# Relative-position products of 32 rows, split by a copy and a difference, in a two-block attention kernel with the order of its first stages changed

### Which function is being tuned?

```python
# block 0: queries, keys and values go through a depthwise 3x3 and a norm over 16 channels
qkv = x @ w_qkv.T + b_qkv
q = layer_norm(dwconv3x3(q, w_pool_q), g_q, b_q)      # k and v likewise
# both blocks: scores with relative positions, by row (h) and by column (w)
attn = einsum('bqc,bkc->bqk', qf * scale, kf)
rel_h = einsum('bhwc,hkc->bhwk', r_q, Rh)             # Rh = rel_pos_h[h - k + 15]
rel_w = einsum('bhwc,wkc->bhwk', r_q, Rw)
attn = attn + rel_h[..., :, None] + rel_w[..., None, :]
o = softmax(attn) @ vf                                # block 0: + ori_q
x = x + (o @ w_proj + b_proj)
# block 1: plain q, k, v; the low-rank products u @ facts @ FacTv are added to q and v
```

### What was edited?

Before, the products of the image's rows have 64 result rows (zeros twice, the values twice), and those of its columns are added onto the first 32. The copy rounds all 64 rows, and one operation multiplies that by -1 or 0 for each partition and adds the sums. After it, both products have 32 result rows (16 for the image's rows, 16 for its columns); ScalarE copies these to 32 partitions, and VectorE writes sum minus copy to the 32 behind. The one-hot constants are laid out to match. GpSimd makes two window copies for each block where it made four.

The order of work is changed as well. The variance and reciprocal deviation of A come ahead of other work on TensorE and ScalarE, and `high(A)` ahead of the statistics of B. The nine taps of C are run as 2, 3 and 4 inside stage 0, where 2 were ahead of it. The key copy of stage 0 goes to ScalarE. The next stage's query copy goes ahead of the last exponential. Both score pairs go ahead of the second pair by key. The first low-rank product moves to stage 0, with two warm-up matmuls left out, and the value tokens are copied behind the maxima of stage 1.

```diff
-        rel_w = sb("rel_w", [128, 4, SIDE, 64], F32R)
+        rel_w = sb("rel_w", [128, 4, SIDE, 32], F32R)
...
-        turn_ps, group_ps, v_ps = {C: bank[5], E: bank[7]}, bank[4][0:HALF], bank[7]
+        turn_ps, group_ps, v_ps = {C: bank[7], E: bank[7]}, bank[4][0:HALF], bank[7]
...
-            return r2[PARITY[r], 2 * g:2 * g + 2, :]
+            return r2[64 * r + 32 * low:64 * r + 32 * low + 32, 2 * g:2 * g + 2, :]
...
-            return ring_bank(g, 2 + r)[0:64, :].rearrange("p (n j) -> p j n", j=2)
-        lora_ps = bank[7][0:HALF, 0:2 * DIM].rearrange("p (t n) -> p t n", t=2)
+            return ring_bank(g, 2 + r)[0:32, :].rearrange("p (n j) -> p j n", j=2)
+        lora_ps = bank[5][0:HALF, 0:2 * DIM].rearrange("p (t n) -> p t n", t=2)
...
+            def move_k(b, g):                       # ScalarE
+                act.wait_ge(picked[b], 2 * g + 2)
+                act.activation(k2[:, 2 * g:2 * g + 2, :], ring_bank(g, 1)[:, :].rearrange("p (j n) -> p j n", j=2),
+                               ACT.Copy).then_inc(moved_k[b], 1)
...
-                move_q(b, s)
+                if s == 0:
+                    move_q(b, s)
...
                 rel_high(b, s, 1)
+                if late_k(b, s):
+                    move_k(b, s)
...
                     exponentials(b, 4 * g + 2)
+                if s < HG - 1:
+                    move_q(b, s + 1)
+                if g >= 0:
                     exponentials(b, 4 * g + 3)
...
-            v_tap_matrices(5, TAPS)
+            v_tap_matrices(5, 7)
+            tile_rstd(A)
+            v_tap_matrices(7, TAPS)
             copy_lora()
             pad_tile(2)
-            tile_rstd(A)
             pad_tile(3)
+            high(A)
             tile_stats(B)
             pad_tile(4)
-            high(A)
             tile_rstd(B)
...
-                dve.scalar_tensor_tensor(out=dst, in0=dst.bitcast(F32), scalar=vec[PARITY[r], MASK:MASK + 1],
-                                         in1=unit_rel_src(g, r), op0=ALU.mult, op1=ALU.add).then_inc(rel_l[b], 1)
+                dve.tensor_tensor(unit_rel_dst(g, r, 1), unit_rel_src(g, r), unit_rel_dst(g, r, 0).bitcast(F32),
+                                  ALU.subtract).then_inc(rel_l[b], 1)
...
-                if late_k(b, s):
-                    move_k(b, s)
...
-            stage(0, 1, {1: lambda: normalise(D), 2: low_d_and_v})
+            stage(0, 1, {0: lambda: add_lora(0), 1: lambda: normalise(D), 2: lambda: low(D)})
+            v_to_tokens()
...
-                        pe.matmul(out[r][0:64, y], rel_w[rows, 2 * b, SIDE - 1 - y, 0:64], heads[r][:, y],
-                                  start=True, stop=False, skip_group_check=True)
+                        pe.matmul(out[r][0:32, y], rel_w[rows, 2 * b, SIDE - 1 - y, :], heads[r][:, y],
+                                  start=(y == 0), stop=False, skip_group_check=True)
...
                 score_pair(b, s, 0)
+                score_pair(b, s, 1)
                 if g >= 0:
                     pair_by_key(b, g, 1)
...
-                score_pair(b, s, 1)
...
             lora_first()
+            variance(A)
             project(0, 2, C, w0)
-            variance(A)
...
             variance(B)
-            convolve(C, 1, 0, 2)
...
                 variance(C)
                 centre_tile(D)
+                lora_second(0)
...
                 variance(D)
-                warm_up(1, bank[5])
-            stage(0, 0, {0: lambda: convolve(C, 1, 2, 5), 4: lambda: convolve(C, 1, 5, TAPS), 6: c_and_d, 7: lambda: warm_up(1, bank[5])})
-            stage(0, 1, {1: d_variance, 3: lambda: turn(C), 4: lambda: lora_second(0), 6: lambda: lora_second(1)})
+            stage(0, 0, {0: lambda: convolve(C, 1, 0, 2), 4: lambda: convolve(C, 1, 2, 5), 5: lambda: convolve(C, 1, 5, TAPS), 6: c_and_d})
+            stage(0, 1, {1: d_variance, 3: lambda: turn(C), 4: lambda: lora_second(1)})
```

More of the change, by code:

```diff
@@ L246, in attention_blocks, with unit_rel_dst @@
         n_padded = {t: i + 1 for i, t in enumerate(order0)}
-        def unit_rel_dst(g, r):
-            return r2[PARITY[r], 2 * g:2 * g + 2, :]
+        def unit_rel_dst(g, r, low):
+            return r2[64 * r + 32 * low:64 * r + 32 * low + 32, 2 * g:2 * g + 2, :]
         def late_k(b, s):
@@ L284, in _ @@
             pool.memset(pad[:], 0.0).then_inc(zeroed, 1)
-            pool.memset(rel_w[:, 0::2, :, 0:32].bitcast(F32), 0.0).then_inc(rel_zeroed, 1)
+            pool.memset(rel_w[:, 0::2, :, 16:32].bitcast(F32), 0.0)
+            pool.memset(rel_w[:, 1::2, :, 0:16].bitcast(F32), 0.0).then_inc(rel_zeroed, 1)
             pool.memset(pick[:].bitcast(F32), 0.0).then_inc(zeroed, 1)
@@ L308, in windows @@
                     src = bass.AP(row.tensor, row.offset, [list(row.ap[0]), [1, SIDE], [1, SIDE]])
-                    first = 32 if k % 2 == 0 else 0
-                    for c in (first, first + 16):
-                        pool.tensor_copy(rel_w[:, k, :, c:c + 16], src).then_inc(rel_set, 1)
+                    first = 16 * (k % 2)
+                    pool.tensor_copy(rel_w[:, k, :, first:first + 16], src).then_inc(rel_set, 1)
             windows(0)
@@ L331, in convolve_pool @@
                         pool.tensor_tensor(acc, acc, tap, ALU.add).then_inc(p_sum, 1)
-            pool.wait_ge(rel_set, 4)
+            pool.wait_ge(rel_set, 2)
             pool.wait_ge(padded, n_padded[D])
@@ L376, in move_q @@
                                ACT.Copy).then_inc(moved_q[b], 1)
+            def move_k(b, g):
+                act.wait_ge(picked[b], 2 * g + 2)
+                act.activation(k2[:, 2 * g:2 * g + 2, :], ring_bank(g, 1)[:, :].rearrange("p (j n) -> p j n", j=2),
+                               ACT.Copy).then_inc(moved_k[b], 1)
             def rel_high(b, g, r):
                 act.wait_ge(rel_done[b], 2 * g + r + 1)
-                act.activation(unit_rel_dst(g, r), unit_rel_src(g, r), ACT.Copy).then_inc(rel_h[b], 1)
+                act.activation(unit_rel_dst(g, r, 0), unit_rel_src(g, r), ACT.Copy).then_inc(rel_h[b], 1)
             def copy_maxima(b, g):
@@ L577, in rel_low @@
             def rel_low(b, g, r):
-                dst = unit_rel_dst(g, r)
                 dve.wait_ge(rel_h[b], 2 * g + r + 1)
-                dve.scalar_tensor_tensor(out=dst, in0=dst.bitcast(F32), scalar=vec[PARITY[r], MASK:MASK + 1],
-                                         in1=unit_rel_src(g, r), op0=ALU.mult, op1=ALU.add).then_inc(rel_l[b], 1)
+                dve.tensor_tensor(unit_rel_dst(g, r, 1), unit_rel_src(g, r), unit_rel_dst(g, r, 0).bitcast(F32),
+                                  ALU.subtract).then_inc(rel_l[b], 1)
             def maximum(b, h):
@@ L796, in centre_tile @@
                     pe.wait_ge(p_sum, 2 * TAPS - D_SPLIT)
-                    pe.wait_ge(w1_set, 2)
+                    pe.wait_ge(v_set[0], 1)
                     parts = [conv_p[0:64, 1, :]]
@@ L806, in turn @@
                 if t == C:
-                    pe.wait_ge(full_set, n_cen[B])
+                    pe.wait_ge(full_set, n_cen[D])
                 for q in range(QT):
@@ L846, in rel_units @@
                 if g == 0:
-                    pe.wait_ge(rel_set, 4 * b + 4)
+                    pe.wait_ge(rel_set, 2 * b + 2)
                 ring_free(b, g, 2)
@@ L855, in rel_units @@
                     for r, rows in enumerate(PARITY):
-                        pe.matmul(out[r][0:64, y], rel_w[rows, 2 * b, SIDE - 1 - y, 0:64], heads[r][:, y],
-                                  start=True, stop=False, skip_group_check=True)
+                        pe.matmul(out[r][0:32, y], rel_w[rows, 2 * b, SIDE - 1 - y, :], heads[r][:, y],
+                                  start=(y == 0), stop=False, skip_group_check=True)
                 for x in range(SIDE):
                     for r, rows in enumerate(PARITY):
-                        mm = pe.matmul(out[r][0:32, :, x], rel_w[rows, 2 * b + 1, SIDE - 1 - x, 0:32], heads[r][:, :, x],
+                        mm = pe.matmul(out[r][0:32, :, x], rel_w[rows, 2 * b + 1, SIDE - 1 - x, :], heads[r][:, :, x],
                                        start=False, stop=True, skip_group_check=True)
@@ L916, in weigh @@
                 pe.wait_ge(v_set[b], 1 if b == 0 and g < HG - 1 else 2)
+                if b == 0 and g == 0:
+                    pe.wait_ge(w1_set, 2)
                 if b == 1 and g == 0:
@@ L1057, in lora_second @@
                 if k == 0:
-                    pe.wait_ge(full_set, n_cen[D])
+                    pe.wait_ge(full_set, n_cen[B])
                 else:
@@ L1137, in shape_constants @@
     for k in range(SIDE):
[L1138 to L1141, removed]
+        for first in range(0, 128, 32):
+            hots[first + k] = t // SIDE == k
+            hots[first + SIDE + k] = t % SIDE == k
     hot = np.zeros((128, 2, 128), np.float32)
```

### What does the profiler show before the change?

How to read it: one execution, slowest core, us unless ns; L and a number is a source line. 1 busy time by engine, 2 the same in 40 slices (tenths; PEclk the granted TensorE clock), 3 DMA queues, 4 the chain that set the end, 5 groups by cost and what they waited for, 6 DMA issues and landing times.

```text
span 101.9 us, 2475 instructions
## 1 busy us (share of the span) xinstructions
PE 91.3 (90%) x1019; PEld 64.2 (63%) x1019; DVE 57.2 (56%) x119; ACT 50.5 (50%) x118; POOL 31.7 (31%) x47
## 2 busy tenths in 40 slices
PE   6779999998699999999699997998799898969990
PEld 2248854886578688655565463894686875846540
DVE  3469996667996896517601055344695665630130
ACT  5016996725065961667556222326037448546720
POOL 7949613999999995000000000000000000000000
PEclk9999999999999999669999999999999999999999
DMA  1999200000000000000000000000000000000002
GB/s 54 330 282 313 66 0 0 0 6 0 3 0 10 0 0 6 3 0 0 0 6 0 0 0 0 0 6 0 0 6 0 0 6 0 0 0 6 0 0 77
DMA packets 2254, 3.02 MB, mean 30 GB/s; under 512 B 370, under 2 KB 1795, under 8 KB 2243
## 3 DMA queue, kind: packets, MB, share of 16 engines
q1 hardware_dynamic: 1346, 1.44, 5.1%
q10 hardware_dynamic: 752, 1.29, 4.2%
q0 software_dynamic: 144, 0.13, 0.5%
HBM read 2.66 MB, written 0.20 MB: 28 GB/s over the span
## 4 chain that ended last, share of the span: by engine, by line
PE 67%; DVE 19%; ACT 6%; DMA 3%; issue 2%
PE bank L935 8%; DVE mx L588 8%; DVE r L581 7%; PE bank L758 7%; PE bank L909 7%; PE bank L856 6%; PE bank L769 6%; PE bank L878 5%; PE bank L923 5%; PE bank L860 3%; PE bank L839 3%; DMA x<-x_t 3%; ACT r L380 3%; PE bank L782 2%; PE bank L743 2%; PE bank L800 2%
## 5 line engine op out<-in xcount | busy, mean ns | idle before, releaser
L588 DVE TENSOR_REDUCE mx<-bank 128x2 fp32r<-128x512 f32 x24 | 15.1, 683 | 5.7 <-PE bank L878 5.7
L390 ACT ACTIVATE pt<-bank 128x512 f32<-128x512 f32 x24 | 13.0, 594 | 7.7 <-PE bank L909 7.6
L581 DVE SCALAR_TENSOR_TENSOR r<-r,vec,bank 64x512 fp32r<-64x512 f32 x12 | 8.9, 743 | 7.2 <-ACT r L380 7.0
L743 PE MATMUL bank<-warm 128*128 128x512 bf16 x33 | 10.3, 435 | 1.0 <-POOL warm L283 1.0
L380 ACT ACTIVATE r<-bank 64x512 fp32r<-64x512 f32 x12 | 7.1, 591 | 7.2 <-PE bank L860 7.0
L328 POOL TENSOR_SCALAR tap_p<-pad,vec 64x256 f32<-64x256 f32 (+1 forms) x11 | 10.4, 942 | 0.0
L758 PE MATMUL bank<-xn,w 96*128 96x256 f32 (+1 forms) x40 | 8.4, 393 | 1.1 <-DVE xn L561 1.1
L878 PE MATMUL bank<-k,q 64*128 64x256 f32 x48 | 7.0, 314 | 2.4 <-DVE r L581 1.8
L909 PE MATMUL bank<-q,k 64*128 64x256 f32 x48 | 8.2, 320 | 1.1 <-ACT mt L386 0.9
L769 PE MATMUL bank<-pad,taps_m 128*128 128x256 f32 x36 | 8.5, 379 | 0.0
L878 PEld LDWEIGHTS bank<-k,q 64*128 64x128 f32 x48 | 4.7, 189 | 5.8 <-DVE r L581 4.6
(11 more groups left out here) (107 smaller groups left out, 174.5 us busy)
## 6 DMA issues: line engine op xcount, KB each, us to landing
wp<-w_proj ACTq DMA_DIRECT2D x1, 576.0 KB, 7.8
w<-w_qkv SPq DMA_DIRECT2D x1, 432.0 KB, 8.0
w<-w_qkv SPq DMA_DIRECT2D x1, 288.0 KB, 4.7
cst<-consts ACTq DMA_DIRECT2D x1, 256.0 KB, 4.8
x<-x_t SPq DMA_DIRECT2D x1, 192.0 KB, 3.0
wpq<-w_proj_q ACTq DMA_DIRECT2D x1, 192.0 KB, 8.0
out_t<-x SPq DMA_DIRECT2D x2, 96.0 KB, 1.8
w<-w_qkv SPq DMA_DIRECT2D x1, 144.0 KB, 4.7
```

Source lines behind the costliest of these rows:

```text
L390: act.activation(pt[:, h, :, :], key_banks[h % 2][:, :].rearrange("p (k n) -> p k n", k=QT), ACT.Exp).then_inc(exped[b], 1)
L581: dve.scalar_tensor_tensor(out=dst, in0=dst.bitcast(F32), scalar=vec[PARITY[r], MASK:MASK + 1], in1=unit_rel_src(g, r), op0=ALU.mult, op1= ...
L588: dve.tensor_reduce(mx[:, h // 4, :, 64 * (h % 2) + h % 4 // 2], ring_bank(h // 4, 4 + h % 4)[:, :].rearrange("p (q n) -> p q n", q=QT), A ...
L743: pe.matmul(to[:, :], warm[:], warm_again, start=True, stop=True)
```

### How fast was the old version?

| what | value |
|---|---|
| time, median of 2 runs | 103.05 us (102.3 to 103.81) |
| profiled execution: its time, its span | 103.73 us, 101.9 us |
| PE busy (share of the span) | 91.3 us (90%) |
| DVE busy | 57.2 us (56%) |
| ACT busy | 50.5 us (50%) |
| POOL busy | 31.7 us (31%) |
| chain that ended last: PE, DVE, ACT | 67%, 19%, 6% |
| in that chain: DVE r L581, PE bank L856, PE bank L860, ACT r L380 | 7%, 6%, 3%, 3% |
| granted TensorE clock, 40 slices of 2.55 us | 0.9 or more, but 0.6 in the two slices from 40.8 to 45.9 us |

### What did the forecast say?

One loop of waits through four engines, containing all six stages' products, was taken to set the end. Terms of 2.8 + 0.6 + 0.7 + 1.4 + 1.0 = 6.5 us off 103.05, plus 0.4 for new waits, gave 97.0 us, range 94.8 to 99.8.

### Faster or slower?

The kernel now needs 3.8% less time.

| | before | after |
|---|---|---|
| time, median | 103.78 us (10 runs) | 99.83 us (11 runs) |
| lowest, highest | 102.3, 105.08 us | 98.54, 100.34 us |
| ratio after / before | | 0.962, 95% interval 0.955 to 0.969 |
| profiled execution: time, span | 103.73, 101.9 us | 98.58, 96.4 us |

The change makes the kernel 3.95 us faster. Ten runs put the kernel before at 103.78 us, 0.7 us above the two runs that the forecast started from.

A forecast was written before the change was run, and what follows sets the result against it.

The forecast's parts named there:

- Products and splits: All six stages: 32-column products save about 0.47 us each, 2.8 us; shorter splits, two in a row in five stages, 0.6 us.
- The head: Block 0's start: rounding of A moves forward over 1 us, taps of C go into waiting time; 1.4 us.
- its risk: Block 0's head: the reciprocal deviation of B, still ahead of the query copy, could lose the head's gain.
- The key copy: Stage 0 of block 0: moved from VectorE to ScalarE, it runs beside the splits; 0.7 us saved.
- two taps: Block 0's head: taps of C ahead of the picks, 0.86 us, go into waiting time behind the query copy.
- the low-rank product less two warm-ups: Stage 0: a low-rank product of 0.82 us enters in place of two warm-ups of 0.23 us.
- The order of the later stages: Stages 0 and 1: low-rank product leaves stage 1's end, VectorE reaches stage 1's maxima a microsecond sooner; 1.0 us net.
- The clock: TensorE, with less slack and fewer warm-ups, gets clock 0.6 for more than 5.1 us; each such 5.1 us costs 2 us.
- bad case of 101.5 us: Strongest way to no gain: longer low clock on TensorE, plus the head's gain lost to B's reciprocal deviation.

### Why was the prediction wrong?

The forecast was 97.0 us, 6.1 us below a start of 103.05 us, with a range from 94.8 to 99.8 us. Measured were 99.83 us after and 103.78 us before: 3.95 us faster. The direction was right. The gain was put too high by half (6.1 us for 3.95), and a start 0.7 us too low made up the rest of the 2.8 us.

The main cause of the measured gain is the shorter products and splits. With these alone, in the old order of work, the kernel took 101.27 us where the kernel before took 103.96 us and the changed one 99.11 us on the same chip: 2.7 us. From A's taps on (the first convolution on TensorE), the new order adds 1.35 us to that in the traces (88.60 to 87.25 us), where the forecast had 3.1 us for it.

- **Products and splits, 2.8 and 0.6 us forecast: right in their own lengths, 2.7 us in the time.** The 32 matmuls of the image's rows take 0.61 us for 1.04, so 0.43 us for each of six stages, 2.6 us; a split takes 682 ns for 743, with 680 ns estimated. In block 1 all of it arrived: the two terms give 1.7 us, and 39.86 us became 38.20 (38.18 with products and splits alone). In block 0 a part went into waits: with these alone, the way from the first to the second products became 0.21 us shorter for 0.55. The first scores came 0.56 us sooner, but what follows them waits for VectorE, which has the maxima and its part of D's convolution to do.
- **The head, 1.4 us forecast: 0.94 us.** The stretch from A's taps to the first products went from 12.11 to 11.17 us. Rounding A moved forward by 1.3 us (18.25 to 16.98 us), but ScalarE still makes the reciprocal deviation of B ahead of the query copy, and that copy came only 0.27 us earlier (19.95 to 19.68 us). The forecast had named this wait as its risk and left it out of the sum. The rest of the 0.94 us comes from the three taps of C that no longer stand ahead of the first products.
- **The key copy, 0.7 us forecast: 0.39 us.** With the copy put back on VectorE, the way from the first to the second products was 0.39 us longer. TensorE has taps to do for most of that time.
- **The failed step: the taps of C behind the first products were never charged.** The forecast moved two taps, 0.86 us, into waiting time. It did not see that the last four, 1.89 us, left waiting time: in the old order TensorE ran them during the splits and the key copy, and with them left out there the scores started at 25.80 us for 25.81. In the new order three earlier taps have that place, and the last four take 1.92 us between the scores and the next picks, where TensorE is busy for 7.12 of the 7.13 us from the first score to the second products. From the first to the second products TensorE did 10.29 us of work for 8.91 and idled 0.57 us for 1.16, so the stretch took 10.86 us for 10.07. The forecast's terms, with 0.35 us for the low-rank product less two warm-ups, make 9.1 us of it. This is the largest single miss, 1.7 us, and holds the 0.3 us of the key copy. With the four taps left out of the changed kernel, the second products came 1.17 us sooner; with five taps ahead of the first products and four during the splits, 0.67 us sooner, and A's taps to the end took 0.53 us less. The 0.57 us of idle time are a wait for the low part of B, which took 0.85 us for 0.43 beside GpSimd; what this cost was not tried by itself.
- **GpSimd, which the forecast left out: a bound close behind.** GpSimd convolves E alone, and TensorE centres E behind the third products. Counted from A's taps, that came at 31.77 us before and 30.06 us after. With the four taps left out TensorE waited 0.69 us for GpSimd there and started at 29.81 us, so 0.25 us of the 1.17 us were left; with the taps earlier it was 29.50 us. So hiding C's taps could not by itself have given back the 1.7 us: with this order and GpSimd's work as it is, the traces show 0.3 to 0.6 us.
- **The order of the later stages, 1.0 us net forecast.** The stretch to the third products gained 0.62 us beside the products' share (7.53 to 6.91 us), as argued. The 0.85 us behind the third products (20.96 to 20.11 us) had not been counted: with both score pairs in a row the four maxima of stage 2 run without the gap of 0.66 us that the old order leaves. For the forecast that gain was luck: it made the total miss smaller.
- **The clock, named as the way to no gain.** It did not fall in the trace of the changed kernel, and it had in that of the kernel before. There it cost 1.5 us, where the forecast had 2 us: with the four taps left out of the kernel before, the stretch from the third products to block 1's norm ran at full clock and took 21.26 us for 22.79. This accounts for the two profiled spans, which lie 5.5 us apart where the medians lie 3.95 us apart. The forecast's bad case of 101.5 us does not follow from its own prices: one more such fall and no gain at the head make 97.0 + 2 + 1.4 = 100.4 us.

### What carries over to other kernels?

When filler work is moved, ask for each piece what it hides behind at the old place and at the new one; a piece that leaves a wait can cost up to its full time where TensorE's queue is full (here 1.17 us of 1.92). Then look for the engine that becomes the limit next: here GpSimd, with 0.3 us of slack left. Terms on different engines add up only as far as the engine that all of them feed, TensorE, has idle time to lose: from the first to the second products TensorE idled 1.16 of 10.07 us before, and no reordering of the same work there could give more. And take filler out with care, since work that costs nothing may be what keeps the clock up.

### What did the runs show of the hardware?

**TensorE idled and lost half of its clock, and work left out made the kernel slower.** Four taps less in the kernel before left TensorE idle for 2.37 us, the granted clock went to 0.50 (1.2 GHz), and 16 score matmuls took 2.08 us, where the changed kernel at full clock took 1.21 us for the same sixteen with its key copy on VectorE. The kernel took 105.43 us beside 103.92 us. The Trainium skill, "TensorE: Matmul & The Clock Gate", section "Part 1: The HAM clock gate (the "warmup" mystery)", lists two states of the array's clock, 1.2 and 2.4 GHz, and says that activity is what releases the higher one; the trace agrees with its 0.50 and 1.00.

In the kernel before the clock fell as well, at about 42 us, but behind a stretch in which TensorE was busy for 7.77 of 8.04 us:

```profile
40.00:42.00 2.00, 2.00 (x54) 1.58 (x52) 0.86 (x2) 1.07 (x2) 0.00 (x0) 0.90 0.05 12
42.00:44.00 2.00, 2.00 (x20) 1.15 (x22) 1.02 (x2) 1.20 (x3) 0.00 (x0) 0.50 0.00 0
```

What set off this one stays open.

**The first microseconds differ between executions.** The five warm-up matmuls behind the group sums took 1.2 us in some traces and 2.3 us in others, and A's taps started at 9.02 to 9.25 us or at 10.70 to 10.78 us accordingly, with the granted clock shown as full in both. The first two lines are of the changed kernel, the last of it with the taps of C earlier:

```profile
5.41 1.24 PE L749 MATMUL bank<-warm 128*128 128x512 bf16 x5
...
8.99 4.08 PE L775 MATMUL bank<-pad,taps_m 128*128 128x256 f32 x18
```

```profile
5.71 2.29 PE L749 MATMUL bank<-warm 128*128 128x512 bf16 x5
```

None of the three traces with the slow start has a fall of the clock later; of the five others three have one in block 0. That is too few to call it a rule.

**A VectorE operation took twice its time beside GpSimd.** The low part of B, 128x256 from two operands in SBUF, took 0.43 us in the kernel before and 0.85 us in the changed one, in the chain; TensorE waited 0.57 us for it. It had started inside GpSimd's addition of two operands and ended 0.27 us behind it:

```profile
21.02 0.73 POOL L331 TENSOR_TENSOR conv_p<-conv_p,tap_p 128x256 f32<-128x256 f32 x1
21.17 0.85 DVE L676 TENSOR_TENSOR lo<-full,hi 128x256 fp32r<-128x256 f32 x1 [0.49 <-ACT hi L482]
22.08 0.39 PE L845 MATMUL bank<-hi,pick 128*128 128x256 f32 x1 [0.57 <-DVE lo L676]
```

The Trainium skill, "SBUF — State Buffer", section "SBUF: two separate sides", says that a VectorE operation with two SBUF inputs and a GpSimd one that reads SBUF take the ports they share in turn, each for its whole length. The trace fits that only roughly, since 0.27 us is less than the operation's own 0.43 us, and the spans on GpSimd are rough. No run here moved the one away from the other. In the kernel before, an operation of VectorE on one tensor (L569, 128x256) took 0.76 us for 0.41 inside such an addition, so that kernel has the effect too, at another place.
